# A scan layer, attention and an expert layer on one core: the output projection and routing of batches 2 and 3 made inside the experts' loop

### What is the reference?

```python
h = x + _attention(_rmsnorm(x, ln1_w), wq, wk, wv, wo)   # 16 heads; ends in out @ wo.T
h = h + _moe(_rmsnorm(h, ln2_w), gate_w, w1, w2, w3)
...
x = x + _layernorm(h_of_the_layer)

def _moe(x, gate_w, w1, w2, w3):                        # 8 experts, 256 hidden, top 2
    logits = xf @ gate_w.T
    rw, sel = jax.lax.top_k(logits, TOP_K)
    rw = jax.nn.softmax(rw)
    for e in range(E):
        we = jnp.sum(jnp.where(sel == e, rw, 0.0), axis=-1)
        h = jax.nn.silu(xf @ w1[e].T) * (xf @ w3[e].T)
        out = out + h @ w2[e].T * we[:, None]
```

### What was edited?

The third section now handles batches 0 and 1 alone. The stages of batches 2 and 3 stand in the experts' loop, each behind a group of the first four blocks (`LATE` gives the group from which a batch counts, `STAGES` the distance of each TensorE stage). Each stage covers half a batch and writes one of two PSUM banks that the experts did not use, `psX`. The copies are made by ScalarE, the sum, norm and selection by VectorE, and the power by GpSimd. The selection and its weights are made in three parts: for batches 0 and 1 between groups 0 and 1, and for batches 2 and 3 at groups 15 and 31, with the weights two groups later. ScalarE's exponential runs three times instead of once.

```diff
+    FIRST = 2
...
-                for b in range(2):
-                    attention_transposed(b + 1)
-                    project(b)
-                for b in range(B):
-                    if b + 2 < B:
-                        project(b + 2)
-                    if b + 3 < B:
-                        attention_transposed(b + 3)
+                attention_transposed(1)
+                project(0)
+                project(1)
...
-                for b in range(3):
+                for b in range(FIRST):
...
-                    add_and_square(b)
-                    if b:
-                        normalise(b - 1)
-                    if b >= 2:
-                        logits_copied(b - 2)
-                normalise(B - 1)
-                logits_copied(B - 2)
-                logits_copied(B - 1)
-                dve.wait_ge(logits_ready, B)
-
-
-def experts(nc, sem, out, xs, xf, ssum, ssum2, rstd, cen, sqr, w1, w3, w2, rT, logits, bc, pool_rstd):
+                add_and_square(0)
+                normalise(0)
+                add_and_square(1)
+                normalise(1)
+                logits_copied(0)
+                logits_copied(1)
+                dve.wait_ge(logits_ready, FIRST)
...
+        psX = pb("psX", [P, 2, HB])
...
+        LATE = {2: 2, 3: 18}
+        STAGES = {0: "turned", 1: "turned", 2: "projected", 3: "projected", 8: "normed", 9: "normed", 10: "routed", 11: "routed"}
+        X_PER = len(STAGES)
+        SQUARE_AT, SUM_AT, NORMED_AT, WEIGHTS_AT = 4, 5, 6, 12
+        WEIGHED = (slice(0, 2 * QT), slice(2 * QT, 3 * QT), slice(3 * QT, 4 * QT))
+        RATIO_AT = (0,) + tuple(g0 + 2 + WEIGHTS_AT for g0 in LATE.values())
...
+        def late_stage(g):
+
+            for k, (b, g0) in enumerate(LATE.items()):
+                if g - g0 in STAGES:
+                    n = list(STAGES).index(g - g0)
+                    return b, STAGES[g - g0], n % 2, k * X_PER + n
...
+                late_root(0)
                 for blk in range(NBLK):
                     pool_rstd(pool, blk + 1, BLK, var_ready, rstd_ready)
+                    if blk == 1:
+                        late_root(1)
...
+                def late(g):
+
+                    if late_stage(g) is None:
+                        return
+                    b, stage, c, n = late_stage(g)
+                    bank = psX[:, n % 2]
+                    if n >= 2:
+                        pe.wait_ge(x_used, n - 1)
+                    if stage == "projected":
+                        pe.wait_ge(x_used, n - 1)
+                    if stage == "normed":
+                        pe.wait_ge(r_ready, n // X_PER + 1)
+                    if stage == "routed":
+                        pe.wait_ge(x_used, n - 1)
+                    for i in range(QT // NB):
+                        q = c * QT // NB + i
+                        if stage == "turned":
+                            last = nc.tensor.transpose(bank[:, i * P:(i + 1) * P], attn[:, b, q, :], ident[:])
+                        if stage == "projected":
+                            last = nc.tensor.matmul(bank[:, i * P:(i + 1) * P], aT[:, c, i * P:(i + 1) * P], w_o[:], start=True, stop=True)
+                        if stage == "normed":
+                            last = nc.tensor.transpose(bank[:, i * P:(i + 1) * P], xn[:, q, :], ident[:])
+                        if stage == "routed":
+                            last = nc.tensor.matmul(bank[:, i * E:(i + 1) * E], rT[:, b, q * P:(q + 1) * P], w_gate[:], start=True, stop=True)
+                    last.then_inc(x_done, 1)
...
                 for g in range(GROUPS):
                     up(g)
                     if g:
                         down(g - 1)
+                    late(g)
...
+                    if g:
+                        late(g - 1)
...
+                    if g in RATIO_AT:
+                        k = RATIO_AT.index(g)
+                        act.wait_ge(diff_ready, k + 1)
+                        nc.scalar.activation(rw[:, 1, WEIGHED[k]], den[:, WEIGHED[k]], ACT.Exp).then_inc(ratio_ready, 1)
...
+                def two_largest(k):
+                    rows = WEIGHED[k]
+                    n = rows.stop - rows.start
+                    lg, backs = logits[:, rows, :], back[:].unsqueeze(1).broadcast_to([P, n, E])
...
+                        ch.chain(nc.vector.reduce_max(top[:, s, rows], lg, AX))
+                        ch.chain(nc.vector.tensor_tensor(eq[:, s, rows], lg, top[:, s, rows].unsqueeze(2).broadcast_to([P, n, E]), ALU.is_equal))
...
+                def late(g):
+
+                    for k, (b, g0) in enumerate(LATE.items()):
+                        xb = xf[:, b * QT:(b + 1) * QT, :]
+                        at = g - 1 - g0
+                        if late_stage(g - 1) is not None and late_stage(g - 1)[0] == b:
+                            _, stage, c, n = late_stage(g - 1)
+                            if stage == "projected":
+                                xc = xf[:, b * QT + c * QT // NB:b * QT + (c + 1) * QT // NB, :]
+                                dve.wait_ge(x_done, n + 1)
+                                nc.vector.tensor_tensor(xc, xc, psX[:, n % 2].rearrange("p (q d) -> p q d", d=DIM), ALU.add).then_inc(x_used, 1)
+                            if stage == "routed":
+                                dve.wait_ge(x_done, n + 1)
+                                nc.vector.tensor_copy(logits[:, b * QT + c * QT // NB:b * QT + (c + 1) * QT // NB, :].rearrange("p q e -> p (q e)"),
+                                                      psX[:, n % 2, 0:QT // NB * E]).then_inc(x_used, 1)
+                        if at == SQUARE_AT:
+                            dve.wait_ge(x_used, k * X_PER + 4)
+                            ch.chain(nc.vector.tensor_tensor(square[:], xb, xb, ALU.mult))
+                        if at == SUM_AT:
+                            ch.chain(nc.vector.reduce_sum(var[:], square[:], AX))
+                            nc.vector.tensor_scalar(var[:], var[:], 1.0 / DIM, EPS, ALU.mult, ALU.add).then_inc(late_var_ready, 1)
+                        if at == NORMED_AT:
+                            dve.wait_ge(root_ready, k + 1)
+                            nc.vector.tensor_tensor(xn[:], xb, root[:].unsqueeze(2).broadcast_to([P, QT, DIM]), ALU.mult).then_inc(r_ready, 1)
+                        if at == WEIGHTS_AT:
+                            dve.wait_ge(x_used, (k + 1) * X_PER)
+                            two_largest(1 + k)
+                        if at == WEIGHTS_AT + 2:
+                            route_weights(1 + k)
...
                 hidden(0)
-                two_largest()
+                two_largest(0)
                 hidden(1)
-                route_weights()
+                route_weights(0)
                 add(0)
                 for g in range(2, GROUPS):
                     hidden(g)
                     add(g - 1)
+                    late(g)
```

More of the change, by code:

```diff
@@ L131, in build @@
         project_and_route(nc, sem, xf, ident, halfneg, xn, ln2w, attn, w_o, w_gate, rT, logits)
-        experts(nc, sem, out, xs, xf, ssum, ssum2, rstd, cen, sqr, w1, w3, w2, rT, logits, bc, pool_rstd)
+        experts(nc, sem, out, xs, xf, ssum, ssum2, rstd, cen, sqr, w1, w3, w2, rT, logits, bc, pool_rstd, ident, halfneg, xn, ln2w, attn, w_o, w_gate)
 def scan_layer(nc, sem, io, xs, xf, ident, halfneg, ssum, ssum2, rstd, cen, sqr, xn, ln1w, ln2w, w_q, w_k, w_v, bc, early, stack_in, early_set):
@@ L1394, in _ @@
             def _(pool):
-                for b in range(B):
+                for b in range(FIRST):
                     pool.wait_ge(var_ready, b + 1)
-                    if b >= 2:
-                        pool.wait_ge(r_ready, b - 1)
                     nc.gpsimd.tensor_tensor(root[:, b % 2], var[:, b % 2], halfneg[:], ALU.pow).then_inc(root_ready, 1)
@@ L1450, in attention_copied @@
                     nc.scalar.activation(aT[:, b % 2], psAT[:], ACT.Copy).then_inc(aT_ready, 1)
-                for b in range(3):
+                for b in range(FIRST):
                     attention_copied(b)
-                for b in range(B):
-                    if b + 3 < B:
-                        attention_copied(b + 3)
+                for b in range(FIRST):
                     act.wait_ge(rT_done, b + 1)
@@ L1485, in logits_copied, with experts @@
                                           psRT[:, 0:QT * E]).then_inc(logits_ready, 1)
-                for b in range(B):
-                    add_and_square(b)
-                    if b:
-                        normalise(b - 1)
-                    if b >= 2:
-                        logits_copied(b - 2)
-                normalise(B - 1)
-                logits_copied(B - 2)
-                logits_copied(B - 1)
-                dve.wait_ge(logits_ready, B)
-def experts(nc, sem, out, xs, xf, ssum, ssum2, rstd, cen, sqr, w1, w3, w2, rT, logits, bc, pool_rstd):
+                add_and_square(0)
[5 more added lines that the diff above has]
```

(75 more changed lines are left out.)

### What does the profiler show before the change?

One profiled execution on the slowest core, in us unless ns is written; L12 is line 12 of the kernel. 1 busy time (PEld: TensorE's weight loads), 2 busy tenths in 40 slices (PEclk: granted clock), 3 DMA queues, 4 the chain that ended last, 5 costly groups with the idle time before them and its releaser, 6 DMA issues. The chain is left out here.

```text
span 1853.7 us, 20342 instructions
## 1 busy us (share of the span) xinstructions
PE 1689.8 (91%) x7632; PEld 718.5 (39%) x7632; DVE 1415.7 (76%) x1990; ACT 1039.6 (56%) x1292; POOL 516.7 (28%) x292
## 2 busy tenths in 40 slices
PE   5888987997877779899999999999999889999997
PEld 2332432442333322233333333333332556666665
DVE  2669989889899688788888888888883345555555
ACT  3777677777656316566666666666668422222221
POOL 3657767867888652000000000000000100000000
PEclk9899999999989869999999999999999879999999
DMA  2000000100110224211111111111000000000000
GB/s 71 1 1 1 0 1 0 41 6 0 34 37 1 80 41 102 65 27 27 27 27 27 27 27 27 27 27 27 1 1 1 1 1 1 6 6 8 11 6 12
DMA packets 32361, 38.60 MB, mean 21 GB/s; under 512 B 7040, under 2 KB 19592, under 8 KB 32264
## 3 DMA queue, kind: packets, MB, share of 16 engines
q1 hardware_dynamic: 32264, 37.31, 8.8%
HBM read 26.94 MB, written 9.96 MB: 20 GB/s over the span
## 5 line engine op out<-in xcount | busy, mean ns | idle before, releaser
L1298 DVE TENSOR_REDUCE mpiece<-banks 128x1 f32<-128x512 f32 x1024 | 639.6, 681 | 95.7 <-PE banks L1136 92.7
L1264 ACT ACTIVATE probs<-psS 128x1024 f32<-128x1024 f32 x512 | 496.1, 1021 | 242.6 <-PE psS L1152 242.1
L457 POOL TENSOR_TENSOR state<-state,cbc 128x1024 f32<-128x1024 f32 x128 | 314.7, 2469 | 137.2 <-DVE state L870 127.8
L870 DVE TENSOR_TENSOR_SCAN state<-dA,psB 128x1024 f32<-128x1024 f32 x128 | 292.5, 2285 | 3.8
L1162 PE MATMUL banks<-probs,vq 128*32 128x512 f32 x2048 | 274.2, 606 | 0.0
L1136 PE MATMUL banks<-k_stack,q_stack 96*128 96x512 bf16 x768 | 266.1, 386 | 4.2 <-DVE mpiece L1298 3.9
L564 PE MATMUL psY<-state,ident 128*128 128x512 f32 x512 | 255.8, 624 | 12.9 <-POOL state L457 12.2
L1152 PE MATMUL psS<-q_stack,k_stack 128*128 128x512 bf16 x768 | 228.6, 380 | 7.3 <-DMA q_stack<-m_parts 6.6
L1597 ACT ACTIVATE gate<-psA 128x512 f32<-128x512 f32 x128 | 76.4, 598 | 255.6 <-PE psU L1569 255.6
L1078 POOL COPY vq<-v_all 128x256 f32<-128x256 f32 x16 | 6.4, 402 | 646.4 <-PE banks L1162 646.3
L1634 DVE TENSOR_TENSOR hT<-gate,psU 128x512 f32<-128x512 f32 x128 | 87.9, 687 | 120.8 <-ACT gate L1597 120.8
(11 more groups left out here) (209 smaller groups left out, 1669.2 us busy)
## 6 DMA issues: line engine op xcount, KB each, us to landing
q_stack<-scratch SPq DMA_DIRECT2D x108, 64.0 KB
k_stack<-scratch SPq DMA_DIRECT2D x108, 64.0 KB
scratch<-parts SPq DMA_DIRECT2D x36, 128.0 KB
early<-scratch SPq DMA_DIRECT2D x72, 64.0 KB
out<-xs SPq DMA_DIRECT2D x8, 256.0 KB, 2.3
scratch_v<-conv_w SPq DMA_DIRECT2D x6, 256.0 KB, 2.0
v_all<-scratch_v SPq DMA_DIRECT2D x3, 512.0 KB, 4.2
scratch<-attn SPq DMA_DIRECT2D x4, 256.0 KB
```

Source lines behind the costliest of these rows:

```text
L457: nc.gpsimd.tensor_tensor(state[:, j % STATES, :], state[:, j % STATES, :], cbc[:, j % CSLOTS, :], ALU.mult).then_inc(hc_ready, 1)
L870: nc.vector.tensor_tensor_scan(state[:, j % STATES, :], dA[:, j % SLOTS, :], psB[:, j % 2, :], 0.0, ALU.mult, ALU.add).then_inc(scans, 1)
L1264: nc.scalar.activation(probs[:, u % 2, pair, :], psS[:, pair, :], ACT.Exp, scale=SCALE).then_inc(exp_done, 1)
L1298: nc.vector.reduce_max(mpiece[:, i % 2, n:n + 1], next_slot(), AX).then_inc(slot_emptied, 1)
```

### What were the times without the change?

| | before |
|---|---|
| median of 3 runs | 1857.29 us (1855.65 to 1858.08) |
| the profiled execution, its own time | 1856.3 us |
| its span in the trace | 1853.7 us |
| TensorE busy | 1689.8 us (91%) |
| VectorE busy | 1415.7 us (76%) |
| ScalarE busy | 1039.6 us (56%) |
| GpSimd busy | 516.7 us (28%) |
| attention's last result | 1454.0 us from the start |
| TensorE's first instruction of the experts | 1500.3 us |
| granted TensorE clock, mean | 0.955 of full speed |

### Did it help?

Run time went down by 0.52%.

The changed kernel takes 1847.19 us (median of 5 runs, 1845.02 to 1848.11) against 1856.07 us for the kernel before (5 runs, 1854.76 to 1858.08). The ratio is 0.9948, with a 95% interval of 0.9935 to 0.9961: 8.9 us faster.

What follows compares the result with a forecast made beforehand. The prediction took the section ahead of the experts as bound by latency, the experts by TensorE. 16.5 (section) + 1.4 (shorter wait) - 10.5 (added TensorE instructions) = 7.4 us gained, so 1850.0 us, range 1845.5 to 1854.5.

Steps and rivals of the forecast that it cites:

- The section: Ahead of the experts: with two batches left, the second batch's logits come near 1483 instead of 1499.5, experts start 16.5 us earlier.
- GpSimd's power: In the chain ahead of the experts: the power on GpSimd takes up to 2.55 us.
- The selection: Early in the experts: 16 rows, not 32; eleven passes of 0.42 us lose about 0.13 each, TensorE's 4.29 us wait shortens by 1.4.
- The clock behind that wait: After TensorE's wait early in the experts: if the shorter wait keeps the clock from falling, 2.6 us more come back.
- The price: In the experts' loop: 96 small TensorE instructions at about 0.11 us each in a saturated stream, 10.5 us at full clock.
- VectorE's late work: In the experts' groups: passes of 1.22 us and the selection on 8 rows, some 3 us, should just hide.
- the way to a slower kernel: TensorE misses its hidden product, clock falls in five or six groups at 2.6 us each, dearer instructions: 1862 us; slower 0.04.
- ScalarE's table swap: In the experts' groups: 1.28 us each way and 0.23 between fits the 2.9 us that ScalarE idles each group.

### Why was the prediction right?

The forecast was 1850.0 us, a gain of 7.4, with a range of 1845.5 to 1854.5. The kernel took 1847.19 us against 1856.07, a gain of 8.9.

**The main cause.** Before the experts, four engines pass one batch after another through a chain in which each waits for the one before, with TensorE mostly at half clock (granted clock 0.67). A batch costs some 9 us there. With batches 2 and 3 taken out, that section shrank from 45.98 to 28.26 us. The same work between the experts' groups cost only TensorE's instructions at full clock, 10.7 us for two batches, as TensorE is busy there all the time and the other engines' shares were hidden. With batch 3 alone moved the section was 37.41 us, and the kernel took 1852.4 us against 1856.7. So the gain comes batch by batch, and does not hang on the last of them.

**The section, forecast at 16.5 us less, gave 17.7.** The chain was read rightly from durations of the kernel before; one term was mis-sized. The forecast gave GpSimd's power (the reciprocal root of the norm, 8 elements in each partition) up to 2.55 us. With two batches it took 1.64 both times, up to 1.8 us less in all, where 1.2 were missing. The forecast did not write out its other terms, so the 0.6 between stays open.

**The selection, forecast at 1.4 us less wait, gave 1.6.** The choice of the two largest logits, for which TensorE waits early in the experts, works on 16 rows instead of 32; a pass took 0.29 us instead of 0.42, and TensorE waited 2.71 us instead of 4.29.

**The clock behind that wait was a question of all or nothing in the forecast, 0 or 2.6 us, and came out between.** The clock still fell (granted clock 0.77 in that stretch, 0.64 before), but less of the work was done at half clock. The stretch to the next group took 7.45 us instead of 8.22 although it held a late stage of 0.44 us, so 1.2 us came back. The whole of what the fall had cost was 3.0 us, as such a group takes 5.22 at full clock, and not 2.6. With the split of the selection alone, and everything else as before, the kernel took 1853.4 us against 1856.7. From the start of the section to the end its trace is 2.7 us shorter, 1.5 up to the end of the wait and 1.2 behind it. So wait and clock together are worth some 3 us, of which the sum of the forecast had 1.4. That a shorter wait is what leaves less work at half clock fits the four kernels and is not shown beyond them: behind waits of 2.71, 2.82 and 3.47 us (in the changed kernel, with the split alone, and with batch 3 alone moved) the group lost 1.8 us, behind 4.29 it lost 3.0.

**The price, forecast at 10.5 us, was right.** The late instructions cost 10.24 us in the long stretch and 0.44 in the one ahead of it. With every late TensorE instruction issued twice the kernel took 1857.15 us, 10.0 more than the changed one, and its trace of the experts was 10.75 us longer, which is the price again.

**That VectorE's late work would just hide was right, and as narrow as said.** The selection on 8 rows took 2.99 us and left 0.4 us before TensorE would have waited. With 2.75 us more of reductions ahead of each of the two late selections, TensorE waited 2.30 us twice, and the kernel took 1851.7 us. So the way to a slower kernel that the forecast feared, TensorE missing its hidden product, is real but was not met. Its price was not as feared: even behind these waits the granted clock stayed at 1.00, where the forecast had it fall at 2.6 us a group. Nor does its figure add up: five or six such falls on top of 1850.0 us give 1863 to 1866 us, not 1862.

**ScalarE's table swap, from silu to the exponential and back, fitted its gap, as forecast.** Both loads and the exponential ran from 1582.11 to 1584.91 us, and the silu of the next group began at 1584.99, when TensorE's product for it was done. The Trainium skill (ScalarE: Activation LUTs, "What ACT_TABLE_LOAD costs") puts a switch at 1.283 us of load and 1.38 us of drain. This trace agrees on the load (1.283 us) and shows no drain beside it: the load began 0.02 us after the silu ended, and the exponential 0.01 us after the load. By the Trainium skill's sum two switches would take 5.3 us, an estimate, and hold up the silu; the measurement decides.

The sum now reads 17.7 + 1.6 + 1.2 - 10.7 = 9.8 us, and the traces show 9.61 less from the start of the section to the end. The 0.2 between lies in the first group of the experts, where one pair of products took 1.43 us instead of 1.21, as the clock rose a little later. The medians show 8.9. The start of the section lay between 1454.3 and 1456.9 us in the six profiled executions, in work that no kernel here changed, so two spans may differ by up to 2.7 us for nothing.

### What carries over to other kernels?

A section bound by a chain across engines can be moved into a section bound by one engine's throughput. Its price there is what it issues on that engine, and its gain is the length of the chain; both can be read from the trace before anything is built. For every other engine, do not ask for its busy share, but for how late the result that the bound engine takes next may be, in that very group: here 2.99 us of work hid, and of 2.75 more, 2.30 showed. Compare stretches from a common event and not whole spans, as work ahead of the change varied by 2.7 us.

### What did the runs show of the hardware?

GpSimd's power on 8 elements took 1.64 us where VectorE was idle and 2.54 where it ran the norm's product, which reads two tiles in SBUF. In the kernel before, three of four began 0.17 us behind the start of that product, which takes 1.22; in one of these VectorE then stood idle, and the time was the same. The first in time ran beside an add with one input in PSUM and, for its last 0.6 us, beside the square of a tile in SBUF, and took 1.65:

```profile
1465.03 1.65 POOL L1399 TENSOR_TENSOR root<-var,halfneg 128x8 f32<-128x8 f32 x1 [91.52 <-DVE var L1473]
...
1466.11 1.22 DVE L1467 TENSOR_TENSOR square<-xf 128x1024 f32<-128x1024 f32 x1
```

In the changed kernel's loop it ran beside `hT`, one of whose inputs is in PSUM, and took 1.64. The lines of that instruction in the kernel before and in the loop of the one after (ns, least, median and most):

```profile
L1399 POOL TENSOR_TENSOR root<-var,halfneg x4: 1645/2544/2548, 1465.0 to 1484.3; 128x8 f32<-128x8 f32 x4
```

```profile
L1581 POOL TENSOR_TENSOR late_root<-late_var,halfneg x2: 1636/1636/1637, 1541.4 to 1630.2; 128x8 f32<-128x8 f32 x2
```

The Trainium skill (GPSIMD Engine Reference, "Specifications") says that GpSimd's SBUF interfaces are shared with VectorE, with contention where a VectorE instruction is in a 2-port performance mode or has two SBUF inputs. The three slow powers agree, with 0.9 us as the cost. The first, whose last part ran beside the square, shows none, and no run here isolated the cause.

A wait of TensorE does not always cost clock. The 2.71 us wait early in the experts was followed by products at half clock (a pair in 1.91 us instead of 1.02). The waits of 2.30 us for the hidden products of groups 16 and 32, in the kernel with 2.75 us more of VectorE work ahead of each late selection, came behind a long stretch without a gap. They were followed by groups of 5.32 us at a granted clock of 1.00:

```profile
1586.21:1591.53 5.32, 5.32 (x24) 3.41 (x25) 2.96 (x7) 2.48 (x3) 0.00 (x0) 1.00 0.01 2
1677.61:1682.93 5.32, 5.32 (x24) 3.41 (x25) 2.96 (x7) 2.48 (x3) 0.00 (x0) 1.00 0.00 0
```

Whether the length of the wait or what went before it made the difference was not tried.
